# Attention in an AdaLN block: the four key chunks of the probability-value product in one step of the score loop

## The edit

In each pair from 1 to 7 the four chunks of `prob_v` are issued together in step 3, behind that step's transposes, where they were issued in steps 2, 3, 4 and 5.

```diff
@@ -1057,8 +1057,9 @@
                                 project_q(it, w + 1)
                             if w == 0 and 3 <= s < 7:
                                 project_out(it, s - 3)
-                            if w >= 1 and 2 <= s < 6:
-                                prob_v(it, w, s - 2)
+                            if w >= 1 and s == 3:
+                                for n in range(T):
+                                    prob_v(it, w, n)
                             if s == 4 and w >= 1:
                                 spread_rec(it, w)
                             if (w, s) == (2, 4):
```

## The program it belongs to

```python
AC = jnp.einsum('bqhd,bkhd->bhqk', q + u, k)
BD = jnp.einsum('bqhd,khd->bhqk', q + v, kr)
prob = jax.nn.softmax((AC + BD) * inv_sqrt_d, axis=-1)
vec = jnp.einsum('bhqk,bkhd->bqhd', prob, val).reshape(b, s_len, H * DH)
h = layer_norm(h + vec @ W_o[i], ln1_g[i], ln1_b[i])
```

## Baseline

| What | Value |
|---|---|
| Time, median of 3 runs | 2559.95 us (2559.62 to 2565.41) |
| Span of the profiled execution, first to last instruction | 2551.5 us |
| TensorE (PE) matmuls busy | 2445.7 us, 96% |
| TensorE weight loads (PEld) busy | 1632.6 us, 64% |
| ScalarE (ACT) busy | 1780.5 us, 70% |
| VectorE (DVE) busy | 1759.7 us, 69% |
| GpSimd (POOL) busy | 930.3 us, 36% |
| Mean granted TensorE clock | 0.979 |

### Its profile

The page is one execution under the profiler, slowest core; times in us unless marked ns, Lnnn a source line. Parts: engine busy times, 40 slices in busy tenths (PEclk is TensorE's granted clock), DMA queues, the critical chain, the costliest instruction groups (busy, mean ns, idle before and its releaser), DMA issues. The chain is left out here.

```text
span 2551.5 us, 45701 instructions
## 1 busy us (share of the span) xinstructions
PE 2445.7 (96%) x13516; PEld 1632.6 (64%) x13516; DVE 1759.7 (69%) x4418; ACT 1780.5 (70%) x3701; POOL 930.3 (36%) x806
## 2 busy tenths in 40 slices
PE   7999999999999999999999999999999999987998
PEld 3656566665666666665666666656666666656997
DVE  7767777676767676777767676767767777774224
ACT  5767777777868676777768687767767686843452
POOL 5434343433434343434344344434343433422000
PEclk8999999999999999999999999999999999997999
DMA  2000000001000000010000000000000000030000
GB/s 78 14 11 1 2 1 1 2 9 35 5 12 1 2 1 2 1 34 10 9 7 1 2 1 2 1 35 9 9 7 1 2 1 2 1 92 2 1 0 17
DMA packets 36409, 27.44 MB, mean 11 GB/s; under 512 B 10744, under 2 KB 32640, under 8 KB 35584
## 3 DMA queue, kind: packets, MB, share of 16 engines
q1 hardware_dynamic: 36096, 23.64, 3.2%
HBM read 22.59 MB, written 1.05 MB: 9 GB/s over the span
## 5 line engine op out<-in xcount | busy, mean ns | idle before, releaser
L738 DVE CUSTOM_DVE_ANT_0 prob<-bank,kr_bias 128x512 f32<-128x512 f32 x1024 | 695.8, 685 | 435.0 <-PE bank L922 424.2
L615 ACT ACTIVATE prob<-prob,neg_max 128x512 f32<-128x512 f32 x1024 | 737.3, 720 | 248.8 <-DVE neg_max L738 231.0
L526 POOL TENSOR_TENSOR k_lo<-k_sum,k_hi 64x512 fp32r<-64x512 f32 x512 | 653.7, 1277 | 516.3 <-DVE k_hi L731 486.1
L930 PE MATMUL bank<-ident,prob 128*128 128x128 f32 x4096 | 615.3, 273 | 1.8
L930 PEld LDWEIGHTS bank<-ident,prob 128*128 128x128 f32 x4096 | 502.1, 139 | 154.1 <-issue 20.7
L947 PE MATMUL bank<-prob_t,v_tok 128*64 128x512 f32 x2064 | 557.3, 622 | 3.2 <-issue 3.1
L921 PE MATMUL bank<-k_hi,q_st 128*128 128x512 f32 x1024 | 483.7, 472 | 0.0
L622 ACT ACTIVATE prob_t<-bank 128x512 f32<-128x512 f32 x512 | 301.6, 589 | 151.9 <-PE bank L930 149.2
L922 PE MATMUL bank<-k_lo,q_st 128*128 128x512 f32 x1024 | 402.5, 393 | 0.0
L745 DVE COPY prob_t<-bank 128x512 f32<-128x512 f32 x512 | 351.5, 686 | 37.3 <-PE bank L930 37.3
L921 PEld LDWEIGHTS bank<-k_hi,q_st 128*128 128x128 f32 x1024 | 192.9, 188 | 251.7 <-DVE neg_max L738 123.8
(11 more groups left out here) (173 smaller groups left out, 2905.5 us busy)
## 6 DMA issues: line engine op xcount, KB each, us to landing
prob_t<-in_L_attn_W_qkv SPq DMA_DIRECT2D x4, 1024.0 KB, 5.5
o_w<-in_L_attn_W_o SPq DMA_DIRECT2D x5, 512.0 KB, 3.8
f_w<-in_L_attn_W_ff SPq DMA_DIRECT2D x10, 256.0 KB, 2.7
kr_feat<-in_L_attn_W_r SPq DMA_DIRECT2D x4, 512.0 KB, 3.3
prob_t<-in_L_attn_W_qkv SPq DMA_DIRECT2D x4, 512.0 KB, 6.6
kr_bias<-in_L_ffn_W SPq DMA_DIRECT2D x1, 2048.0 KB, 8.7
kr_bias<-in_L_ffn_W SPq DMA_DIRECT2D x4, 512.0 KB, 9.7
h_tok<-in_L_attn_x SPq DMA_DIRECT2D x4, 256.0 KB, 4.0
```

Source lines behind the costliest of these rows:

```text
L526: pool.tensor_tensor(k_lo[to, p % 2, a, :], k_sum[r, :], k_hi[r, p % 2, a, :].bitcast(F32), ALU.subtract)\
L615: act.activation(prob[:, j % N_PROB, :], prob[:, j % N_PROB, :], ACT.Exp, scale=-1.0, bias=neg_max[:, j % N_PROB:j % N_PROB + 1], accum_ou ...
L738: dve.tensor_tensor_reduce(prob[:, j % N_PROB, :], psS[j % 3][:], kr_bias[:, 2 * w + a, :], -SCALE, 3e38, ALU.add, ALU.min, neg_max[:, j % ...
L930: mm = pe.transpose(psT[j % 2][:, n * P:(n + 1) * P], prob[:, j % N_PROB, n * P:(n + 1) * P], ident[:])
```

## Timing with the edit

Faster: a run takes 2.2% less time than it did.

The kernel takes 2505.05 us (median of four runs, 2502.37 to 2505.86) against 2559.78 us before: a ratio of 0.978, 95% interval 0.9766 to 0.9794, 54.7 us less. The profiled execution spans 2500.5 us against 2551.5 us, with a mean granted clock of 0.974 against 0.979. TensorE's matmuls are busy 93.4 us less (2445.7 to 2352.3 us), but the span is only 51.0 us shorter: TensorE stands still 42.4 us longer.

What follows compares the result with a forecast made beforehand. The prediction took TensorE to bound the steady part of a head pair. About 0.67 us saved in each of 112 pairs, 75 us in all, from 2559.78 us gave 2487 us, range 2455 to 2540.

Steps and rivals of the forecast that it cites:

- the entry and exit of each group of chunks: On TensorE, a single chunk between transposes and scores costs 1.19 us with its switching, four 4.76 us; joining saves switching.
- The saving per pair: In pairs 1 to 7 of each pass: four chunks cost 4.1 us together against 4.76 us, about 0.67 us saved.
- The group at the start of a pass: Four chunks already issued together for the carried-over pair: 4.53 us recorded, about 3.9 us at full clock, 4.1 us with entry.
- TensorE stands still nowhere there: In the steady part of a head pair TensorE never idles, so the whole 75 us lies on the path setting the end.
- Its slack: VectorE, like ScalarE, has some 3 us of slack in a pair of 15.7 us, so most of the saving should stand.
- The rival: Both engines run dry in the group, TensorE waits 1.2 us in each of 112 pairs: about 2620 us; slower, chance 0.11.
- The next pair's key and query work: During the 4 us group without scores or transposes, this work should roughly fill the gap for ScalarE and VectorE.

## Looking back

### Why the prediction was right, and where its sum failed

The direction and the range (2455 to 2540 us) held; 2487 us was forecast and 2505.05 us measured, 54.7 us less than before. The main cause of the gain is the one that was forecast, the entry and exit of each group of chunks on TensorE: joining four chunks is worth 1.00 us in a pair, 112 us in 112 pairs, and some 65 us of it did not reach the end. Four single chunks cost 4.76 us, one group of four 3.76 us, and two groups of two (measured in a kernel that issues the chunks in twos in steps 2 and 4 of pairs 1 to 6) 2 x 2.05 = 4.10 us; pairs 1 and 6, where nothing else limits, became 0.98 and 0.96 us shorter with one group and 0.68 and 0.66 us with two. Each join of two chunks is worth about a third of a microsecond, in groups that stand in steps 2, 3 and 4 alike. The Trainium skill, page TensorEngine Tiling (Array Packing), section Key Properties, says that a change of tiling mode drains TensorE; the trace agrees in this, that behind 128x128 transposes the chunk's 128x64 matmuls start 0.18 us later than the next scores do (0.53 against 0.35 us). No run here separates a drain from other causes of the entry and exit.

Two terms were mis-sized, in opposite ways, so it is partly luck that the forecast came within 18 us.

- The saving per pair was put at 0.67 us; it is 1.00 us. The group at the start of a pass served as the model, and only 1.1 us of it were taken as run at the 1.2 GHz level. At full clock the group takes 3.58 us, not 3.9 us. The 1.1 us behind those, from 1304.90, ran at a granted clock of 0.91, which is some 0.1 us of the difference; the rest was not followed. 112 pairs would have given 112 us, not 75 us.
- The step that failed is "TensorE stands still nowhere there", by which the whole saving lay on the path that sets the end. TensorE stood still 42.4 us longer than before. Of the 112 us 65 us did not come: about 21 us in pairs 1 to 6, 15 us in pair 7 (it became 0.09 us shorter instead of 1.00 us), and 29 us between the passes.

The largest part is the end of a pass. TensorE's sequencer, which hands the matmuls to a queue ahead of their execution, branches back to the start of the loop, which takes 3.3 to 3.9 us before and after at the second and third end of a pass in each layer. Before, the chunk in step 5 and the transposes behind it were still queued when the sequencer came to the branch, 0.88 us before the last transposes began; with the group in step 3 the queue is empty, the last transposes wait for VectorE's copies, and the branch starts 0.11 us after them. So the next pass starts later, by 0.8 to 1.1 us at the second and third end in the first layer. A branch that starts 0.99 us later at 15 ends is some 15 us of the 29 us. Some 9 us more are longer branches at the first end of each layer (4.6 to 4.9 us before, 5.5 to 6.3 us after) and between layers (3.5 to 4.3 us before, 5.0 to 5.5 us after). In them the packet on the instruction queue, behind which each of these branches ends, starts 0.7 to 1.8 us later, with other loads in flight. Moving the last pair's group from step 3 to step 5 lets the branch start 2.63 us before the last transposes, and the kernel takes 2476.01 us instead of 2505.05 us. The last pairs and the stretches behind them then take 465.3 us in all, where it was 492.7 us with the group in step 3 and 464.7 us before the change: the loss is undone, and against before the change nothing is saved there. With the last pair alone grouped in step 3, and all others as before, the kernel is slower than before (2572.38 us). With the last pair alone put back it takes 2497.64 us.

The second part is VectorE. Its slack was taken as an average, 11.81 us of work in 15.7 us; behind a group the steps are 0.90 us short, and where VectorE carries the layer norm it falls behind. The first step of pair 2 takes 2.51 us for 1.62 us, which is 14 us in 16 passes. Moving VectorE's four scalings in pair 1 behind one copy brings that step to 1.59 us and the kernel to 2494.34 us, 10.7 us less than the changed kernel. The like delay in the first step of pair 7 (1.48 us for 0.90 us), behind the statistics in pair 6, is 9 of the 15 us that pair 7 lacks; it was seen in the trace only.

The third part is the clock. The granted clock is 0.50, the 1.2 GHz level, for the two projections of one pass that follows 3.85 us without a matmul, and 0.90 in the same place before, after 2.64 us. A window of each (length, busy us by engine, granted clock), after and then before:

```profile
1407.85:1410.70 2.85, 2.85 (x7) 1.81 (x7) 1.11 (x2) 0.00 (x0) 0.00 (x0) 0.50 0.03 9
```

```profile
1436.86:1438.56 1.70, 1.70 (x6) 1.04 (x6) 0.58 (x1) 0.00 (x0) 0.00 (x0) 0.90 0.08 19
```

These projections take 2.85 us at all twelve pass starts inside a layer after the change; before, they took from 1.58 to 2.86 us, 25.5 us in all against 34.2 us. From the first projection to the pass's first transposes the twelve are 6.6 us longer in all. This is a part of the 29 us.

The rival, that both engines run dry in the group and TensorE then waits 1.2 us in every pair, did not come true: in pairs 3 to 5 0.82 to 0.99 us of the saving stood. The next pair's key and query work does fill the group, as forecast: in the 3.58 us of the one group looked at VectorE is busy 3.52 us and ScalarE 3.36 us.

What stays open: why the row loads at the first end of each layer take longer in some kernels. With the last pair put back, branch and row loads are issued at the same time relative to the last transposes as before the change, to 0.1 us; yet the last of the 720 packets starts 3.3 to 3.8 us behind these transposes where it was 1.7 to 2.2 us, and the branch takes 6.1 to 6.7 us where it took 4.6 to 4.9 us.

### What to carry to other kernels

Matmuls of another tile shape, strewn between others, paid an entry and an exit each time here; joining them paid per join, and the price is read from starts, with the pieces apart and together. Before counting the saving for every repetition, look at the places where the busy engine's surplus had covered something: the tail of a loop, where queued matmuls hide the branch, and the steps where another engine has extra work. The last repetition's long group cost time here when it stood early, and none when it stood late.

### What was not expected of the hardware

The taken branch at the end of a pass, 3.3 us of TensorE's sequencer or more, is part of the kernel's time unless matmuls are queued behind which it can run; where a loop ends and falls through, the same branch took 0.08 us. Not every taken branch costs that: in a shorter loop behind the layers, with some 400 records of TensorE's sequencer in a turn against some 940 in a pass, the taken branch took 0.22 to 0.26 us. The Trainium skill, page Runtime: NRT & Kernel Launch, section Instruction fetch mechanics, says that a taken branch to a target outside the fetched window stalls for a fetch by DMA. The traces agree: each of the 105 long branches holds one 16 KB packet on the instruction queue and ends 1.1 to 1.6 us after it, and the short ones hold none. Where row loads are in flight the packet starts late, and the branch takes up to 6.7 us. The Trainium skill, page Advanced Engine Details and Errata, section Control Flow Timing, gives about 108 ns for a compare-and-branch. The branches here took 0.07 to 0.09 us where they fell through and 0.22 us or more where they were taken, and the measurement decides.
